# Reordering the start of the first blocks, one block's low parts and the own block's silu in an eight-core state-space and feed-forward kernel

### What is the reference?

```python
x = u + attn(layernorm(u))
x = x + ffn(layernorm(x))

def attn(u):
    z, xBC, dt_raw = split(u @ in_proj_w.T)          # 1024, 1024+2*128, 64 columns
    x, B, C = split(silu(causal_conv4(xBC) + conv_b))
    dt = softplus(dt_raw + dt_bias);  A = -exp(A_log)
    y = chunked_scan(x, dt, A, B, C) + x * D         # state carried over all tokens before
    yg = y * silu(z)
    return (yg * rsqrt(mean(yg*yg) + eps) * norm_weight) @ out_proj_w.T

def ffn(x):                                          # fwht: Walsh-Hadamard transform
    x = fwht(x * SU_ug) / 64
    h = silu(x @ W_gate.T * s_gate) * (x @ W_up.T * s_up)
    return fwht(h * SU_dp) / 64 @ W_down.T * s_down
```

### Which lines change?

There are six edits. (1) The first 256 tokens come in two transfers, each with its own semaphore, and TensorE transposes them tile by tile, each when its normalization is done. (2) GpSimd's first weight low part waits until these tokens are normalized. (3) ScalarE makes only one weight high part ahead of the tokens' high parts, and in block 0 the later ones come after the evacuations that they were ahead of. (4) The very first projection waits for one low part at a time instead of for all four. (5) VectorE makes the four low parts of block 1 ahead of the first pair of convolutions of block 0, instead of one before and three after, and in block 1 the second addition to the state's sum is put one projection later (after tile 8 instead of 7). (6) After block 4's convolutions ScalarE applies silu to x, B and C first and to z after.

```diff
--- before.py
+++ after.py
@@ -57,7 +57,7 @@
 NEXT_AT = [{5: 0, 6: 1, 7: 2, 8: 3}, {5: 0, 6: 1, 7: 2, 8: 3}, {3: 0, 4: 1, 6: 2, 8: 3}, {2: 0, 4: 1, 6: 2, 8: 3}]
 ROWS_AT = [2, 4, 2, 2]
 FIRST_LOW = 5
-WEIGHTS_AT = {1: (4,), 2: (5,), 3: (6, 7), 4: (8,), 5: (9, 10)}
+WEIGHTS_AT = {2: (4,), 3: (5, 6), 4: (7, 8), 5: (9, 10)}
 FIRST_RING = 8
 ATANH = (1.0, 0.33333158, 0.20012427, 0.13980709, 0.14087329)
 
@@ -281,7 +281,7 @@
         w_in = [sem(f"w_in{n}") for n in range(NM)]
         w_hi_done, w_lo_done = sem("w_hi_done"), sem("w_lo_done")
         zeroed, own_zeroed = sem("zeroed"), sem("own_zeroed")
-        u_in = [sem(f"u_in{i}") for i in range(2)]
+        u_in, second_in = [sem(f"u_in{i}") for i in range(2)], sem("second_tokens_in")
         var_ready, rs_ready, xn_done = sem("var_ready"), sem("rs_ready"), sem("xn_done")
         xnt_ps, xt_hi_done, xt_lo_done, own_x_done = sem("xnt_ps"), sem("xt_hi_done"), sem("xt_lo_done"), sem("own_x_done")
         proj_ps = sem("proj_ps")
@@ -378,7 +378,8 @@
                 t0 = TOK0[b] // P
                 sp.dma_start(un[b % 2][:, 0:ALL[b] // P, :], u[:, t0:t0 + ALL[b] // P, :]).then_inc(u_in[b % 2], 16)
 
-            load_u(0)
+            sp.dma_start(un[0][:, 0, :], u[:, 0, :]).then_inc(u_in[0], 16)
+            sp.dma_start(un[0][:, 1, :], u[:, 1, :]).then_inc(second_in, 16)
             sp.dma_start(ident[:], a["c_ident"]).then_inc(ident_in, 16)
             for n in range(NM - 1):
                 sp.dma_start(w_raw(n), a["w_in"][n]).then_inc(w_in[n], 16)
@@ -481,6 +482,8 @@
 
             def low_weights(n):
                 pool.wait_ge(w_hi_done, n + 1)
+                if n == 0:
+                    pool.wait_ge(xn_done, SUB[0])
                 nc.gpsimd.tensor_tensor(w_lo[:, n], w_raw(n), r32(w_hi[:, n]), ALU.subtract).then_inc(w_lo_done, 1)
 
             def head(b, i):
@@ -654,11 +657,10 @@
                 nc.scalar.activation(b_rows[n % 2][:], s_ps[:, 0:NS], ACT.Copy).then_inc(b_copied, 1)
 
             SPLIT = C_B + 5
-            for n in range(2):
-                high_weights(n)
+            high_weights(0)
             for k in range(KD):
                 high_part(0, k)
-            for n in range(2, 4):
+            for n in range(1, 4):
                 high_weights(n)
             act.wait_ge(vec_in, 16)
             nc.scalar.activation(aneg, aneg, ACT.Exp).then_inc(a_exp, 1)
@@ -754,11 +756,11 @@
                     nc.scalar.activation(em[j % 2][:, r, :], d_ps[n % 2], ACT.Exp).then_inc(dec_exp, 1)
 
 
+            silu(b, C_C, SPLIT + 2)
+            silu(b, SPLIT + 3, NR - 1)
+            copy_z(Z_AMONG)
             act.wait_ge(z_copied, Z_AMONG)
             nc.scalar.activation(z[:, 0:Z_AMONG, :], z[:, 0:Z_AMONG, :], ACT.Silu).then_inc(z_gated, 1)
-            copy_z(Z_AMONG)
-            silu(b, C_C, SPLIT + 2)
-            silu(b, SPLIT + 3, NR - 1)
             for t in range(Z_AMONG + 1, Z_FRONT):
                 copy_z(t)
             act.wait_ge(added, NBK)
@@ -796,6 +798,8 @@
                 first = sum(ALL[:b]) // P
                 dve.wait_ge(u_in[b % 2], 16 * (b // 2 + 1))
                 for i in range(n):
+                    if b == 0 and i == 1:
+                        dve.wait_ge(second_in, 16)
                     chain.inc(nc.vector.bn_stats(stats[:, i, :], un[b % 2][:, i, :]))
                 if b:
                     dve.wait_ge(rs_ready, b)
@@ -916,12 +920,9 @@
             apply(1, range(2, SUB[1]))
             start_dt(0)
             finish_dt(0)
-            low_part(1, 0)
-            conv(0, 0)
-            low_part(1, 1)
-            low_part(1, 2)
-            low_part(1, 3)
-            for pair in range(1, 5):
+            for k in range(KD):
+                low_part(1, k)
+            for pair in range(5):
                 conv(0, pair)
             weights_to_end(0)
             take_dt(1)
@@ -1087,8 +1088,10 @@
                 pe.wait_ge(xt_lo_done, KD * (b + 1) + sum(at <= i for at in NEXT_AT[b]))
                 nc.tensor.matmul(t_ps[:], tile_had[:], rot[n // ROT_ROWS][:, n % ROT_ROWS, :], start=True, stop=True).then_inc(rot_ps, 1)
 
-            def products(dst, n, m, hi, lo):
+            def products(dst, n, m, hi, lo, first=False):
                 for k in range(KD):
+                    if first:
+                        pe.wait_ge(xt_lo_done, k + 1)
                     nc.tensor.matmul(dst, w_hi[:, n, k, 0:m], hi[:, k], start=(k == 0), stop=False)
                     nc.tensor.matmul(dst, w_hi[:, n, k, 0:m], lo[:, k], start=False, stop=False)
                     ins = nc.tensor.matmul(dst, w_lo[:, n, k, 0:m], hi[:, k], start=False, stop=(k == KD - 1))
@@ -1119,12 +1122,13 @@
                     pe.wait_ge(w_lo_done, n + 1)
                 if own and n == W_C:
                     pe.wait_ge(w_lo_done, NM)
-                if i == 0:
+                if b and i == 0:
                     pe.wait_ge(xt_lo_done, (b + 1) * KD)
                 free_bank(b, turn(b, i))
                 size, m = ALL[b], (NH if n == W_DT and not own else P)
                 dst = bank(b, i)
-                ins = products(dst[0:m, 0:size], n, m, xt_hi[b % 2][:, :, 0:size], xt_lo[b % 2][:, :, 0:size])
+                ins = products(dst[0:m, 0:size], n, m, xt_hi[b % 2][:, :, 0:size], xt_lo[b % 2][:, :, 0:size],
+                               b == 0 and i == 0)
                 if own and n == W_C:
 
                     last = slice(SIZES[-1] - CONV, SIZES[-1])
@@ -1190,8 +1194,12 @@
                 ins.then_inc(z_done, 1)
 
             pe.wait_ge(ident_in, 16)
-            for k in range(KD):
-                transpose_norm(0, k)
+            for i in range(SUB[0]):
+                pe.wait_ge(xn_done, i + 1)
+                for k in range(KD):
+                    ins = nc.tensor.transpose(xt_bank(0, k)[:, i * P:(i + 1) * P], un[0][:, i, k * P:(k + 1) * P], ident[:])
+                    if i == SUB[0] - 1:
+                        ins.then_inc(xnt_ps, 1)
             for b in range(NBK + 1):
                 for i in range(len(TILES[b]) + 1):
                     project(b, i)
@@ -1204,7 +1212,9 @@
                         dt_rows(b)
                     first = ROWS_AT[b] if b < NBK else 2
                     s = (i - first) // 2
-                    if b and 0 <= s < SUB[b - 1]:
+                    if (b, i) == (1, 8):
+                        add_rows(0, 1)
+                    if b and 0 <= s < SUB[b - 1] and (b, i) != (1, 7):
                         if b < NBK:
                             rows(b - 1, s) if i % 2 == 0 else add_rows(b - 1, s)
                         elif i % 2 == 0:
```

### What did one profiled run look like?

How to read it: one execution, slowest core, us unless ns; L and a number is a source line. 1 busy time by engine, 2 the same in 40 slices (tenths; PEclk the granted TensorE clock), 3 DMA queues, 4 the chain that set the end, 5 groups by cost and what they waited for, 6 DMA issues and landing times. The chain is left out here.

```text
span 357.7 us, 5983 instructions; the slowest of 8 cores (351.3 to 357.7 us)
## 1 busy us (share of the span) xinstructions
PE 327.5 (92%) x2148; PEld 255.0 (71%) x2148; DVE 247.7 (69%) x447; ACT 188.6 (53%) x354; POOL 123.3 (34%) x175
## 2 busy tenths in 40 slices
PE   0788889899999999999999988999998989999994
PEld 0787567686777867777888865554456889999992
DVE  2889968999879977699599536885336364444424
ACT  2486176339643387435652387644154566666631
POOL 3594335104231122312320603421123185555531
PEclk9999899999999999999899999999899999999998
DMA  7997011000500057000530007140873475554101
GB/s 178 289 320 240 24 18 15 0 0 2 177 2 0 0 143 211 0 3 0 67 53 0 21 12 243 37 150 2 238 234 147 153 251 186 176 178 118 60 30 59
DMA packets 21157, 36.11 MB, mean 101 GB/s; under 512 B 4488, under 2 KB 6280, under 8 KB 20616
## 3 DMA queue, kind: packets, MB, share of 16 engines
q1 hardware_dynamic: 19016, 34.42, 31.1%
q0 software_dynamic: 2112, 1.31, 2.9%
HBM read 32.12 MB, written 4.92 MB: 104 GB/s over the span
## 5 line engine op out<-in xcount | busy, mean ns | idle before, releaser
L1092 PE MATMUL first_sum<-xt_hi,w_hi 128*128 128x512 f32 (+2 forms) x116 | 43.6, 376 | 0.5 <-DVE dt_work L855 0.5
L829 DVE SCALAR_TENSOR_TENSOR even_blocks<-raw,scan_vectors,even_blocks 128x256 f32<-128x256 f32 (+1 forms) x84 | 42.4, 570 | 1.7 <-ACT even_blocks L635 1.6
L1092 PE MATMUL first_half<-xt_hi,w_hi 128*128 128x512 f32 (+3 forms) x92 | 37.8, 411 | 5.9 <-DVE xt_lo L814 3.3
L1093 PE MATMUL first_sum<-xt_lo,w_hi 128*128 128x512 f32 (+2 forms) x116 | 39.4, 340 | 0.0
L1094 PE MATMUL first_sum<-xt_hi,w_lo 128*128 128x512 f32 (+2 forms) x116 | 39.4, 340 | 0.0
L829 DVE SCALAR_TENSOR_TENSOR odd_blocks<-raw,scan_vectors,odd_blocks 128x512 f32<-128x512 f32 x54 | 37.6, 760 | 0.1
L499 POOL COPY raw<-halo 128x3 f32<-128x3 f32 x45 | 16.8, 378 | 58.4 <-DVE even_blocks L829 37.3
L1093 PE MATMUL first_half<-xt_lo,w_hi 128*128 128x512 f32 (+3 forms) x92 | 34.3, 372 | 0.0
L1094 PE MATMUL first_half<-xt_hi,w_lo 128*128 128x512 f32 (+3 forms) x92 | 34.2, 371 | 0.0
L505 POOL COPY halo<-raw 128x3 f32<-128x3 f32 x36 | 13.2, 368 | 58.2 <-ACT odd_blocks L635 35.1
L634 ACT ACTIVATE raw<-first_sum 128x512 f32<-128x512 f32 (+1 forms) x28 | 14.0, 499 | 36.4 <-PE first_sum L1094 35.1
(11 more groups left out here) (262 smaller groups left out, 875.9 us busy)
## 6 DMA issues: line engine op xcount, KB each, us to landing
gu_w_raw<-in_w_gate SPq DMA_DIRECT2D x16, 256.0 KB, 4.0
gu_w_raw<-in_w_up SPq DMA_DIRECT2D x16, 256.0 KB, 4.8
dn_w_raw<-rotated_dram SPq DMA_DIRECT2D x16, 256.0 KB, 2.7
u_tiles<-in_u SPq DMA_DIRECT2D x3, 1024.0 KB, 9.8
odd_blocks<-in_w_in SPq DMA_DIRECT2D x10, 256.0 KB, 10.4
odd_blocks<-in_w_out SPq DMA_DIRECT2D x2, 1024.0 KB, 7.8
u_tiles<-in_u SPq DMA_DIRECT2D x2, 512.0 KB, 5.5
z<-in_w_down SPq DMA_DIRECT2D x1, 1024.0 KB, 13.2
```

Of the source, the lines that this page charges most:

```text
L829: ins = nc.vector.scalar_tensor_tensor(acc, raw_at(b, ci)[:, k:k + size], cw[:, t, k:k + 1], acc, ALU.mult, ALU.add)
L1092: nc.tensor.matmul(dst, w_hi[:, n, k, 0:m], hi[:, k], start=(k == 0), stop=False)
L1093: nc.tensor.matmul(dst, w_hi[:, n, k, 0:m], lo[:, k], start=False, stop=False)
```

### How long did it take before?

| what | value |
|---|---|
| time, median of 3 runs | 359.43 us |
| time of the profiled execution | 359.48 us |
| its span on the slowest core (core 2) | 357.7 us |
| spans of the eight cores | 351.3 to 357.7 us |
| mean granted TensorE clock of the cores | 0.982 to 1.000 |
| PE (TensorE matmul) busy | 327.5 us, 92% |
| DVE (VectorE) busy | 247.7 us, 69% |
| ACT (ScalarE) busy | 188.6 us, 53% |
| POOL (GpSimd) busy | 123.3 us, 34% |
| PE and DVE busy from 40 to 60 us | 19.03 and 16.16 of 20 us |
| PE and DVE busy from 60 to 80 us | 18.76 and 19.59 of 20 us |
| PE busy from 80 to 160 us | 80.00 of 80 us |
| granted clock from 30 to 40 us | 0.88 |
| POOL and DVE busy from 20 to 30 us | 10.00 and 9.54 of 10 us |

### What happened to the run time?

Change in run time: -1.3%.

The changed kernel takes 354.95 us against 359.43 us (medians of five runs each). The ratio of the runs to those of before is 0.9868, with a 95% interval of 0.9846 to 0.9889: 1.3% faster, 4.5 us by the medians.

What follows compares the result with a forecast made beforehand. TensorE, busy 92% of the span, was taken to set the end; the terms 2.2 - 0.4 + 0.8 + 0.3 + 1.1 = 4.0 us gave 355.4 us, expected between 353.0 and 357.8 us.

Steps and rivals of the forecast that it cites:

- The wait at block 1's start: Start of block 1: TensorE's 2.31 us wait for low parts behind a convolution pair shrinks, removing about 2.2 us.
- A bank that comes free later: Around block 1's start: the moved convolution pair frees a raw slot and so a bank later, giving back about 0.4 us.
- The clock: After block 1's start wait: slow matmuls (0.63 instead of 0.40 us) lose about 1.6 us; half, 0.8 us, counted as gain.
- The later addition to the state's sum: In block 1: putting the addition to the state's sum later gains about 0.3 us.
- The own silu: End of block 4: TensorE waits for its own z tile only and starts the chunks 1.1 us earlier.
- The start: Start of block 0: first product perhaps 2.5 us earlier, from 13.14 us, but nothing counted for it.

### Why the prediction came out near, and where its steps missed

Forecast were 355.4 us and a gain of 4.0 us; measured were 354.95 us and 4.5 us. The main cause is the order of the low parts: with them ahead of the first pair of convolutions, TensorE no longer waits 2.31 us at the start of block 1 and its clock no longer falls right behind; with that edit alone it took 44.5 us from block 0's decay sums to block 2, and before 48.2 us on the cores with the fall. The second cause is the own silu ahead of z's, 1.2 us. That the sum came so near is partly luck: its term for the clock was 0.7 us too low and its term for the later addition 0.8 us too high, and the two errors cancel.

- *The wait at block 1's start (2.2 us forecast).* From the decay sums of block 0 to the first product of block 1 it took 4.8 us before and 2.25 us after (32.73 to 34.98 us), so 2.5 us went. On the slowest cores 1.9 us of it is seen at block 1's start (36.85 to 34.98 us), since block 0's decay sums came 0.7 us later (32.07 and 32.73 us).
- *A bank that comes free later (0.4 us back forecast).* Block 1 lasted 42.1 us with the low parts first alone, and 41.9 us before on cores without a fall of the clock: 0.2 us. With the start edits in both kernels, and the addition in its old place, it was 41.8 with and 41.9 us without the low parts first, so nothing. The term was too large.
- *The clock (0.8 us forecast, as half of 1.6).* Mis-sized: the fall behind block 1's start is gone from all eight cores, where five had it, the slowest one among them. It is worth 1.5 us there (block 1 lasts 43.5 us with it and 41.9 without). Nothing called for halving it: the granted clock had fallen behind a wait of 2.3 us, and that wait was to go nearly whole.
- *The later addition to the state's sum (0.3 us forecast).* This step failed, with its sign. With the addition put back, block 1 lasted 41.8 instead of 42.3 us. The prediction gave no reason for its 0.3 us. The edit does take away a wait of TensorE of 1.2 us for the weighted rows, but VectorE was busy 19.59 of 20 us from 60 to 80 us, and TensorE meets it again at once: at the transposes that come next it waits 1.7 us for low parts.
- *The own silu (1.1 us forecast).* Right: 50.3 to 49.1 us between block 3's decay sums and the chunks, in every core without a fall of the clock in between. TensorE's own z tile is the next limit, as said, and the chunks give nothing back.
- *The start (nothing forecast for the first tokens' two transfers, their transposes tile by tile, the held low part and the later weight copies).* Right for the whole change, since without these edits it took 355.23 us and the mean span of the cores was 350.8 us with and without them, but not as a statement on the edits. The first product comes 2.8 us earlier (9.7 instead of 12.5 us in the median) and the decay sums of block 0 no earlier (32.7 and 32.4 us), because VectorE's chain from 20 us on is nearly where it was (its normalization of block 1 starts at 19.85 instead of 20.22 us). But with only these edits one run took 357.76 us, 2 us less than before. The mean span was 0.7 us shorter (354.3 and 355.0 us), so how much they bring alone isn't settled. The traces show where it comes from: TensorE waits longer in block 0, its clock falls there in six of eight cores, and in five of these it comes out of block 0 so late that it waits 0.5 to 1.3 us at block 1's start instead of 2.3 us. None of the six has the fall at block 1, where it costs 1.5 us. The low parts take the same wait and the same fall away by another road, so the two gains overlap: with the low parts put back into the changed kernel it took 356.55 us, and not the 358 us of a sum.

On the slowest cores the terms are: block 1's start 1.9 us, the fall of the clock 1.5 us, the silu about 1.2 us, less 0.5 us for the addition: 4.1 us of the 4.5 us between the spans (357.7 and 353.2 us). The rest lies behind the start of the chunks (143.2 and 142.8 us from there to the end), and its cause is open. Open too is which core is last: that hangs on falls of the clock near 172 and 250 us that come in some cores and not in others, before and after, at about 1.5 to 2 us each.

### What carries over to other kernels?

Ahead of a gap in which the costly engine waits, look what stands in front of its releaser in the releaser's own order: a convolution pair of 2.46 us whose result nobody wanted yet cost 2.3 us of TensorE's time and a fall of its clock. When one wait is taken away by running further ahead, read the next wait for the same engine before a gain is booked; where the engine behind it was full, as here, the later place was the worse one by 0.5 us. And an early start brings the next stage forward only as far as the next full engine lets it through; where two edits remove the same wait and the same fall of the clock, that loss is to be counted once.

### What did the runs show of the hardware?

- TensorE's clock falls to 1.2 GHz behind waits of 2.3 us, and not every time. At block 1's start it fell on 12 of the 17 cores that waited 2.3 us there (in three kernels), on none of the 15 that waited 0.5 to 1.3 us, and on none of the 30 that did not wait. In block 0 of the changed kernel TensorE waits twice (2.39 and 2.25 us on the slowest core), and 7 of 8 cores have a fall there. A fall also came behind shorter waits: on one core of the kernel before at 21.6 us, behind waits of 0.7 and 0.9 us. Cores with the same waits differ, and so do their spans (351.3 us for a core without a fall before the end, 357.7 us for one with three).
- VectorE's work is slower beside GpSimd's. Two normalizations of 128x512 took 1.94 us while GpSimd made a weight's low part (before, at 8.09 us), and 1.00 us with that work held back (changed kernel, at 6.59 us). The Trainium skill, page "SBUF — State Buffer", section "Who interferes with whom", says that such a tensor-scalar operation can take a port pair shared with GpSimd, and that the second one is then held up for the whole instruction of the first; the trace agrees in kind. The next pair, left beside GpSimd's work, still took 1.93 us (at 19.85 us).
- A table load of ScalarE, ahead of the first of the two silus of block 4, took 1.28 us in either order, and there was one in either case. The Trainium skill, page "ScalarE: Activation LUTs", section "What ACT_TABLE_LOAD costs", gives about 1283 ns for it, and the trace agrees.
